# Blank pairs stored by SyncE, and a degree histogram split into 64 low by 50 high values

**Trace summary.** One profiled execution on the slowest core, in us unless ns is written; L12 is line 12 of the kernel. 1 busy time (PEld: TensorE's weight loads), 2 busy tenths in 40 slices (PEclk: granted clock), 3 DMA queues, 4 the chain that ended last, 5 costly groups with the idle time before them and its releaser, 6 DMA issues. The chain is left out here.

```text
span 6045.2 us, 80251 instructions
## 1 busy us (share of the span) xinstructions
PE 2021.6 (33%) x18019; PEld 1712.4 (28%) x18020; DVE 3093.1 (51%) x5173; ACT 858.3 (14%) x1258; POOL 3137.6 (52%) x3335
## 2 busy tenths in 40 slices
PE   2001121210000344666664378785877000000001
PEld 1001121210000324555553368784742000000000
DVE  9324777775534457888884355664444222222221
ACT  0201222211128311111110000110024000000000
POOL 0364766567750035665441477763000577777774
PEclk9555555555555667888886566765989555555555
DMA  9321000000039624333230244334048222222221
GB/s 411 146 26 17 6 6 6 6 5 4 3 98 327 262 87 63 78 75 70 64 59 23 44 49 55 60 57 153 3 195 348 41 51 53 56 51 52 50 48 36
DMA packets 360017, 490.26 MB, mean 81 GB/s; under 512 B 242303, under 2 KB 266496, under 8 KB 359936
## 3 DMA queue, kind: packets, MB, share of 16 engines
q0 software_dynamic: 118064, 135.36, 14.4%
q1 hardware_dynamic: 225072, 271.20, 13.3%
q10 hardware_dynamic: 16800, 82.74, 3.3%
HBM read 366.74 MB, written 122.29 MB: 81 GB/s over the span
## 5 line engine op out<-in xcount | busy, mean ns | idle before, releaser
L1726 POOL DMA_INDIRECT gathered<-TAB,gat_idx x1000 | 968.4, 968 | 485.1 <-issue 293.1
L882 POOL DMA_INDIRECT PAIR<-pair,pair_at x876 | 864.0, 986 | 395.9 <-issue 395.9
L2242 POOL DMA_INDIRECT e_rows<-FEATURES,e_idx x876 | 840.4, 959 | 274.0 <-issue 267.0
L1789 PE MATMUL banks<-at_z,ident 128*128 128x156 f32 (+1 forms) x4900 | 783.0, 336 | 171.2 <-DVEq L1918 170.7
L1789 PEld LDWEIGHTS banks<-at_z,ident 128*128 128x128 f32 x4900 | 774.2, 240 | 177.9 <-issue 177.8
L2350 DVE TENSOR_TENSOR e_z<-e_rows,e_attr 128x512 f32 x116 | 80.3, 692 | 927.2 <-DMA e_rows<-FEATURES,e_idx 836.7
L810 PE MATMUL banks<-differs,ident_b 128*128 128x32 bf16 (+6 forms) x3642 | 192.0, 222 | 804.5 <-DVEq L754 804.5
L2421 PE MATMUL banks<-ident,oxt 128*64 128x128 f32 x25 | 6.8, 420 | 1323.6 <-ACT oxt L2409 1323.6
L810 PEld LDWEIGHTS banks<-differs,ident_b 128*128 128x128 bf16 x3642 | 183.5, 119 | 810.2 <-issue 810.2
L2421 PEld LDWEIGHTS banks<-ident,oxt 128*64 128x64 f32 x25 | 3.3, 157 | 1324.9 <-issue 1323.8
L1758 PE MATMUL banks<-own_thirds,ident_b 128*128 128x468 bf16 (+1 forms) x900 | 264.8, 410 | 302.7 <-ACT at_z L1934 258.2
(11 more groups left out here) (416 smaller groups left out, 4558.1 us busy)
## 6 DMA issues: line engine op xcount, KB each, us to landing
PAIR<-fill ACTq DMA_DIRECT2D x25, 3200.0 KB, 34.7
rows<-PAIR SPq DMA_DIRECT2D x100, 800.0 KB
prow<-PAIR SPq DMA_DIRECT2D x25, 3200.0 KB
at_codes<-CODES SPq DMA_DIRECT2D x50, 768.0 KB
KEPT<-A SPq DMA_DIRECT2D x25, 800.0 KB, 14.6
A<-KEPT SPq DMA_DIRECT2D x25, 800.0 KB, 22.1
gathered<-TAB,gat_idx POOLq DMA_INDIRECT x1000
PAIR<-pair,pair_at POOLq DMA_INDIRECT x876, 2.1
```

The costliest lines, as they stand in the source:

```text
L882: pool.indirect_dma_start(g["PAIR"], at, pair[:, k, c, :], None, bounds_check=OFF - 1, oob_is_err=False).then_inc(rest_out if j else first ...
L1726: pool.indirect_dma_start(G[:, b, c, :], None, left, at).then_inc(g_in[b], 16)
L1789: mm = pe.matmul(bank(g, 4)[:, 0:wd], g["ident"][:, :], z[:, b, k, :], start=(k == 0), stop=(k == NS - 1))
L2242: pool.indirect_dma_start(G[:, k, c, :], None, table, at).then_inc(g_in[q], 16)
```

**Starting point.**

| what | us |
|---|---|
| median of 3 runs | 6046.56 (6043.42 to 6050.37) |
| profiled execution's own time | 6046.99 |
| its span in the trace | 6045.2 |
| PE busy | 2021.6 (33%) |
| DVE busy | 3093.1 (51%) |
| ACT busy | 858.3 (14%) |
| POOL busy | 3137.6 (52%) |

**Task.**

```python
def reference(x, src, dst, edge_attr_64, edge_weight, ...):
    edge_index = jnp.stack([src, dst])
    h = jnp.maximum(_layernorm(x, axis=-1), 0.0)
    x = x + _L0_gnn_ref(h, edge_index, ...)
    h = jnp.maximum(_layernorm(x, axis=-1), 0.0)
    x = x + _L1_gnn_ref(h, edge_index, ...)
    h = jnp.maximum(_layernorm(x, axis=-1), 0.0)
    x = x + _L2_gnn_ref(h, edge_index, edge_weight)
    h = jnp.maximum(_layernorm(x, axis=-1), 0.0)
    x = x + _L3_gnn_ref(h, edge_index, edge_attr_64, ...)
    return x
...
deg = jax.ops.segment_sum(jnp.ones(src.shape[0], x.dtype), dst, num_segments=n)
```

**Modification.** SyncE issues the 25 blank stores, after its two loads and before it waits for NI; ScalarE no longer does. The destination is split at 6 bits instead of 7: one-hots are 64 low and 50 high values. Each column of edges takes two matmuls, one with the even and one with the odd high values, into the lower and the upper 64 partitions of the same PSUM columns.

```diff
+HL = P // 2
...
-        oh_lo = s.sb("oh_lo", [P, 2, HG, P], BF16)
-        oh_hi = s.sb("oh_hi", [P, 2, HG, T], BF16)
+        oh_lo = s.sb("oh_lo", [P, 2, HG, HL], BF16)
+        oh_hi = s.sb("oh_hi", [P, 2, HG, 2 * T], BF16)
...
         def _(sp):
             sp.dma_start(dst_i[:, :], g["dst"][0:EP].rearrange("(p c) -> p c", p=P)).then_inc(in_dst, 16)
             sp.dma_start(g["X"][:, :, :], g["x"].rearrange("(t p) f -> p t f", p=P)).then_inc(in_x, 16)
+            sp.wait_ge(fill_set, 2)
+            pair = g["PAIR"].rearrange("(t p d) c -> t p (d c)", t=T, p=P)
+            for t in range(T):
+                sp.dma_start(pair[t], fill[:, :, :].rearrange("p d c -> p (d c)"),
+                              max_dma_last_dim=8192).then_inc(g["pair_fill"], 16)
             sp.wait_ge(ni_written, 16 * T)
...
                     for c in range(HG):
-                        mm = pe.matmul(hist[:, 0:T], oh_lo[:, i, c, :], oh_hi[:, i, c, :], start=False, stop=False,
-                                       skip_group_check=True)
+                        for odd in range(2):
+                            mm = pe.matmul(hist[odd * HL:(odd + 1) * HL, 0:T], oh_lo[:, i, c, :],
+                                           oh_hi[:, i, c, odd:2 * T:2], start=False, stop=False, skip_group_check=True)
...
         def _(act):
-
-            act.wait_ge(fill_set, 2)
-            pair = g["PAIR"].rearrange("(t p d) c -> t p (d c)", t=T, p=P)
-            for t in range(T):
-                act.dma_start(pair[t], fill[:, :, :].rearrange("p d c -> p (d c)"),
-                              max_dma_last_dim=8192).then_inc(g["pair_fill"], 16)
             for j in range(-(-T // 4)):
...
-            st.mark(dve.tensor_scalar(part_i[:, 0, :], dst_i[:, :], P - 1, None, ALU.bitwise_and))
-            st.after(dve.tensor_scalar(part_i[:, 1, :], dst_i[:, :], int(math.log2(P)), None, ALU.logical_shift_right))
+            st.mark(dve.tensor_scalar(part_i[:, 0, :], dst_i[:, :], HL - 1, None, ALU.bitwise_and))
+            st.after(dve.tensor_scalar(part_i[:, 1, :], dst_i[:, :], int(math.log2(HL)), None, ALU.logical_shift_right))
...
-                    dve.tensor_tensor(oh_lo[:, i], free_bcast(lo_b[:, bass.ds(b * 2 * HG + i * HG, HG)], 0, P),
-                                      free_bcast(g["iota_b"][:, :], HG, 0), ALU.is_equal).then_inc(onehots_ready[i], 1)
-                    dve.tensor_tensor(oh_hi[:, i], free_bcast(hi_b[:, bass.ds(b * 2 * HG + i * HG, HG)], 0, T),
-                                      free_bcast(g["iota_b"][:, 0:T], HG, 0), ALU.is_equal).then_inc(onehots_ready[i], 1)
+                    dve.tensor_tensor(oh_lo[:, i], free_bcast(lo_b[:, bass.ds(b * 2 * HG + i * HG, HG)], 0, HL),
+                                      free_bcast(g["iota_b"][:, 0:HL], HG, 0), ALU.is_equal).then_inc(onehots_ready[i], 1)
+                    dve.tensor_tensor(oh_hi[:, i], free_bcast(hi_b[:, bass.ds(b * 2 * HG + i * HG, HG)], 0, 2 * T),
+                                      free_bcast(g["iota_b"][:, 0:2 * T], HG, 0), ALU.is_equal).then_inc(onehots_ready[i], 1)
```

**Outcome.** Change in run time: -0.67%.

The changed kernel took 6008.88 us (6000.58 to 6013.69, 4 runs) against 6048.47 us (6043.42 to 6051.93) for the kernel before: a ratio of 0.9933, 95% interval 0.992 to 0.9945. That is 39.6 us by the medians, where the forecast was 6000 us and a gain of about 47 us. The profiled execution's own time is 6000.58 us, its span 5998.8 us.

The account below looks back on a forecast made before the run. The first stage was taken as a serial chain paced by VectorE's one-hots and ScalarE's store issuing. Ranks 54 us sooner, cut by the last stores to about 47 us at the list's read, gave 6000 us, range 5988 to 6018.

Parts of the forecast that it names:

- The one-hots: First stage, VectorE: the two one-hots take about 1.02 and 0.83 us, a pair 1.68 us; 62 pairs save about 33 us.
- about 1.05 us for 26 matmuls: First stage, TensorE: matmuls double to 26, about 1.05 us a group at the same spacing, still below VectorE's 1.68.
- The danger that was named: First stage, TensorE: alternating array halves break pipelining, 5.2 us per group, histogram 322 us, kernel about 6200 us; chance 0.06.
- The ranks were forecast near 167 us: First stage: ScalarE's copies start near 118 us instead of 172, ranks near 167 instead of 220.7, a gain of 54 us.
- The 6 us that the forecast allowed for it: End of first stage: list's writes finish near 201 us unhindered; sharing the DMA engines puts the read near 207.
- The step that was mis-sized: End of first stage, list's read: put near 207 instead of 254.38 us, a gain of about 47 us.
- the stores leave the DMA engines near 201 us: First stage, DMA engines: blank stores at 426 GB/s fill them until about 201 us; SyncE issues them no faster.
- the read stood behind the stores in its queue: First stage, SyncE: its read of the list stands behind the blank stores in its queue; no separate size given.
- nothing later would absorb the gain: Stages after the first: nothing later can absorb the gain of about 47 us.

**Why the forecast was right, and its gain 7 us too large.**

The main cause of the measured gain of 39.6 us (6048.47 to 6008.88) is that the chain from the histogram to the ranks starts sooner, and it takes both parts of the change together. (After the ranks GpSimd writes a list of the nodes in their order, SyncE reads it back, and the second function can start.) In the kernel before, two things had to be over before ScalarE could copy the key rows: the histogram, at 148.4 us, and ScalarE's own issuing of 25 stores, which held it from 7.0 to 170.6 us. With the stores moved to SyncE alone, the histogram became the limit and the kernel took 6021.76 us, a gain of 20.9. With the new histogram alone, the degrees came 32.2 us sooner, ScalarE was still issuing until 174.7 us, and the time didn't move (ratio 1.0006, 0.9996 to 1.0016). Together, the copies began at 118.6 instead of 171.9 us and the ranks were there 53.8 us sooner.

- The one-hots, the 0/1 rows that VectorE makes for the histogram, were costed from two sizes of the same instruction as 0.15 us plus 1.04 ns an element, giving 1.02 and 0.83 us and a pair every 1.68 us. Measured: 1.01, 0.82 and 1.68 us. The step was right.
- TensorE was expected to need about 1.05 us for 26 matmuls, at the spacing of before, and to stay hidden behind VectorE. It took 0.87 us, 34 ns apart instead of 40. The danger that was named, matmuls that no longer overlap when they alternate between two halves of the array, didn't show. The Trainium skill says in TensorEngine Tiling (Array Packing), under Key Properties, that changing the tiling mode drains TensorE but that tiles of one mode work independently; the 0.87 us agrees with the second part, as all 26 have one shape, and no run here shows what a change of mode costs.
- The ranks were forecast near 167 us and the read of the list near 207 us. Measured: 166.7 and 206.2. That the list's small writes would share the DMA engines with the last blank stores was right: their landing went from 2.1 to 7.9 us. The 6 us that the forecast allowed for it were put down without a working, so that they came out is luck.
- The step that was mis-sized is the read itself. The sum had the stores leave the DMA engines near 201 us, as in the kernel before, so that the read, near 207, met none of them; it took the read's issue, 207 against 254.4 us, as the end of the loss, and silently kept the 3.4 us that the read took before. But the stores were held up as well: beside the list's writes the DMA rate fell from 426 to 328 GB/s, most engines had stores until about 208 us and one until 215.9 (with the new histogram alone, and no writes beside the stores, that one was done at 208.4), and the read took 11.3 us. The lead fell by 7.9 us more, from 48.2 to 40.3 us. Some 200 of its 3200 packets went only when the last store was through. The forecast did say that the read stood behind the stores in its queue, and put no price on it.
- With five of the stores issued later, out of the way of the list, the read was issued at 199.9 us and landed in 3.4, and the second function started 14.2 us sooner than with the change alone; the kernel took 0.9915 of the time before (0.9897 to 0.9933). So the 13.5 us between the ranks' gain of 53.8 and the stage's of 40.3 us are what the last stores cost.
- With the read issued by ScalarE instead, it landed in 7.9 us, and this too was set by the stores: a sixteenth of the read waited until the last store was through, at 212.7 us there instead of 215.9. From 209.5 to 212.5 us 13 store packets of 6400 bytes passed and 11 read packets of 16. The Trainium skill says in DMA: Bandwidth & Descriptors, under Queues, rings and completion order, that a DMA engine takes turns between the queues it has work for, packet by packet; the 13 and 11 packets agree with that, and show how little such turns give a read of tiny packets.
- That nothing later would absorb the gain was right: the scatters of the third function began 39.2 us sooner, and the whole kernel gained 39.6.

**What to carry to other kernels.**

Two engines that end at 148 and 171 us cover each other: undo them singly and one is worth 21 us and the other nothing, together 40. Before moving a store to another queue, look at what small transfer on the critical path will now run beside its tail, and price the landing of that transfer as well as its issue. Here its last sixteenth came only when the last store was through; another queue hardly helped, and issuing the last stores after it did. An engine that issues many large stores is not free while it issues: here 25 stores of 3200 KB held ScalarE for 164 us of the some 194 us (from 7 to about 201) that the transfers took.

**What the runs showed of the hardware that was not expected.**

Issuing was no small matter. 25 DMA instructions held ScalarE for 163.59 us while the DMA engines moved 426 GB/s. The first three took 0.4 to 1.2 us each; the median was 7.6 us, about the 7.7 us in which 3200 KB pass at that rate, and the longest took 15.6 us. The Trainium skill says in DMA: Bandwidth & Descriptors, under Issuing engines are not separate DMA queues, that starting DMAs from several engines only saves the time to initiate them, "which is usually small relative to the DMA itself". That they share the engines agrees with the traces here; that the time is small does not hold for these 25 stores, which ScalarE issued at the pace at which they moved.

One engine's worth of work set when the transfers were over. In the kernel before, most engines were done with the stores at about 200 us, and the last at 204.3; with the change it was about 208 and 215.9 us, and some 200 of the 3200 packets of the list's read went only after that.

The granted clock of TensorE did not matter in a stage of small matmuls. In the kernel before, a stretch of the third function (columns: stretch, us, PE, PEld, DVE, ACT and POOL busy, clock, DMA share, GB/s):

```profile
600.00:1000.00 400.00, 80.89 (x1505) 77.53 (x1505) 287.76 (x754) 81.39 (x79) 288.05 (x294) 0.50 0.04 6
```

and the run with the new histogram alone:

```profile
180.00:600.00 420.00, 21.08 (x372) 19.39 (x370) 151.45 (x310) 59.01 (x47) 212.99 (x219) 1.00 0.18 39
600.00:1000.00 400.00, 81.11 (x1507) 77.66 (x1507) 288.40 (x750) 84.55 (x82) 287.99 (x294) 1.00 0.04 6
```

At a granted clock of 0.50 (1.2 GHz) 1505 matmuls took 80.89 us, and at 1.00 (2.4 GHz) 1507 took 81.11 us. In that run the clock read 1.00 from the start to about 1725 us, although TensorE had no matmul between the key transposes, over at about 181 us, and the read of the list, used at 261.77 us; in the kernel before it read 0.50 from 180 us, after the transposes, to 1716 us. The executions of the kernel before had a mean clock of about 0.62 or about 0.75 over the span, and eight of each took 6041.3 and 6041.6 us on average. Why the clock stayed up in some and not in others, no run here shows.
